# Two attention layers of a graph network on one core: index columns read in place, logits kept in PSUM, end terms copied by ScalarE

## The diff under test

POOL no longer copies index columns: each gather takes its column of `srcT` itself, and the waits for the landing of the earlier half go with the copy. The logits stay in the PSUM banks in which the transposes leave them: the target term is added in place, the edge term is added from PSUM into `X`, the leaky step writes back to PSUM, and the maximum scan and the subtraction read PSUM. The penalty mask of the maximum scan is read from SBUF (bf16) instead of a PSUM bank, so ScalarE fills two banks with masks instead of three. ScalarE makes the two copies of the end terms that VectorE made.

```diff
@@ -621,21 +621,13 @@
                     if l + half == 0:
                         pool.wait_ge(S("idx"), NSUP)
                         pool.wait_ge(S("v_over"), 16 * (NB - 1))
-                    if l + half > 0:
-                        for s in range(RS):
-                            pool.wait_ge(S(f"row{s}"), quartered(s) + ((2 * l + half) if s < RS - 1 else (l + half)) * 16 * SUP)
-                    if l > 0 and half == 0:
-                        for h in range(2):
-                            pool.wait_ge(S(f"got{h}"), halves(l - 1))
-                    pool.tensor_copy(idx[:, :], srcT[:, half * RS * SUP:(half + 1) * RS * SUP]).then_inc(S("idx"), 1)
-                    pool.wait_ge(S("idx"), NSUP + 2 * l + half + 1)
                     for s in range(RS):
                         if half:
                             pool.wait_ge(S("sum"), NSUP + 1 + l * PAIRS + (s + 1) * PPS)
                         for j in range(SUP):
                             came = S(f"got{j // (2 * TPR)}") if half and s == RS - 1 else S(f"row{s}")
                             pool.indirect_dma_start(rows[:, s, j, :], None, row_table[l],
-                                                    bass.IndirectOffsetOnAxis(ap=idx[:, s * SUP + j:s * SUP + j + 1], axis=0)).then_inc(came, 16)
+                                                    bass.IndirectOffsetOnAxis(ap=srcT[:, (half * RS + s) * SUP + j:(half * RS + s) * SUP + j + 1], axis=0)).then_inc(came, 16)
 
 
                 pool.wait_ge(S("loop_out"), 16 * (l + 1))
@@ -825,7 +817,7 @@
                         act.activation(oh16[h][:, :], oh16[h][:, :], ACT.Relu, bias=ones[:, 0:1], scale=-1.0).then_inc(S("lo_oh"), 1)
 
                 act.wait_ge(S("hw"), NG * (l + 1))
-                for i, m in enumerate((cont, contn, pen)):
+                for i, m in enumerate((cont, contn)):
                     a = act.activation(bank(4 + i)[0:Q, :], m[:, :], ACT.Copy)
                 a.then_inc(S("masks"), 1)
                 digits(0, True)
@@ -848,6 +840,11 @@
                         act.wait_ge(S("msg"), l * MSGS + n)
                     m = min(SLOTS, NSUP - n) * SUP
                     act.activation(bank(7)[:, 0:m * H].rearrange("p (t h) -> p t h", h=H), aT[:, n * SUP:n * SUP + m, :], ACT.Copy).then_inc(S("alpha"), 1)
+                    if n == 0:
+                        act.wait_ge(S("exp"), 3 + 2 * l)
+                        ends = scan_tile(2, 2).rearrange("p h c -> p (h c)").rearrange("p (c h) -> p h c", h=H2)
+                        act.activation(ends[:, 0:H, :], scan_tile(0), ACT.Copy)
+                        act.activation(ends[:, H:H2, :], scan_tile(1), ACT.Copy).then_inc(S("el"), 1)
                     if n == SLOTS:
                         act.wait_ge(S("back_in"), 32 * (l + 1))
                         act.activation(fl(nodes[0]), fl(nodes[0]), ACT.Identity, bias=vcol[:, 6 + l:7 + l]).then_inc(S("res"), 1)
@@ -1877,23 +1874,24 @@
                 V8 = scan_tile(2, 2).rearrange("p h c -> p (h c)").rearrange("p (c h) -> p c h", h=H2)
                 AD, L, X, M = (scan_tile(i) for i in range(4))
                 v.wait_ge(S("masks"), l + 1)
-                going, backing, penal = (bank(4 + i)[0:Q, :] for i in range(3))
+                lg = ps[0:Q, 0:H, :]
+                going, backing = (bank(4 + i)[0:Q, :] for i in range(2))
                 running_sum(H2, scan_tile(0, 2), lambda h: V8[:, :, h], going)
                 for h in range(H):
                     v.wait_ge(S("xT"), l * H + h + 1)
-                    i = v.tensor_tensor(X[:, h, :], bank(h)[0:Q, :], AD[:, h, :], ALU.add)
+                    i = v.tensor_tensor(lg[:, h, :], lg[:, h, :], AD[:, h, :], ALU.add)
                     if h == H - 1:
                         i.then_inc(S("held"), 1)
                     else:
                         c.did(i)
                 v.wait_ge(S("held"), l + 1)
                 v.wait_ge(S("ael_in"), 16 * (l + 1))
-                step(v.tensor_tensor(X, X, M, ALU.add))
-                step(v.scalar_tensor_tensor(X, X, 0.2, X, ALU.mult, ALU.max))
-                running_max(H, AD, lambda h: X[:, h, :], penal)
+                step(v.tensor_tensor(X, lg, M, ALU.add))
+                step(v.scalar_tensor_tensor(lg, X, 0.2, X, ALU.mult, ALU.max))
+                running_max(H, AD, lambda h: lg[:, h, :])
                 from_ends(H, M, lambda h: AD[:, h, :], backing)
                 step(v.tensor_tensor(M, M, L, ALU.max))
-                v.tensor_tensor(X, X, M, ALU.subtract).then_inc(S("xm"), 1)
+                v.tensor_tensor(X, lg, M, ALU.subtract).then_inc(S("xm"), 1)
                 v.tensor_tensor(L, L, M, ALU.subtract).then_inc(S("elm"), 1)
                 v.wait_ge(S("exp"), 2 + 2 * l)
                 running_sum(H, AD, lambda h: X[:, h, :], going)
@@ -1901,11 +1899,6 @@
                     v.wait_ge(S("wb"), 1 + l * H + h + 1)
                     v.tensor_copy(aT[:, :, h].rearrange("p (q k) -> p k q", k=TPR),
                                   bank(h)[:, 0:T].rearrange("p (k q) -> p k q", k=TPR)).then_inc(S("wT"), 1)
-                v.wait_ge(S("wT"), H * (l + 1))
-                v.wait_ge(S("exp"), 3 + 2 * l)
-                ends = scan_tile(2, 2).rearrange("p h c -> p (h c)").rearrange("p (c h) -> p h c", h=H2)
-                c.did(v.tensor_copy(ends[:, 0:H, :], AD))
-                v.tensor_copy(ends[:, H:H2, :], L).then_inc(S("el"), 1)
 
 
                 for s in range(NSUP):
```

## The computation

```python
def gat_conv(x, src, dst, edge_attr, W, att_src, att_dst, W_edge, att_edge, bias):
    # self loops are added: loop_attr is the mean of the incoming edge_attr
    src, dst = concatenate([src, loop]), concatenate([dst, loop])
    h = (x @ W).reshape(n, HEADS, C)
    a_src, a_dst = (h * att_src).sum(-1), (h * att_dst).sum(-1)
    a_edge = ((ea @ W_edge).reshape(-1, HEADS, C) * att_edge).sum(-1)
    alpha = leaky_relu(a_src[src] + a_dst[dst] + a_edge, 0.2)
    m = segment_max(alpha, dst, n)
    alpha = exp(alpha - m[dst])
    alpha = alpha / (segment_sum(alpha, dst, n)[dst] + 1e-16)
    return segment_sum(alpha[:, :, None] * h[src], dst, n).reshape(n, H) + bias
...
h = relu(layer_norm(relu_layer(x)))
g = elu(layer_norm(clip(gat_conv(h, ...) + h, -10, 10)))
g2 = elu(layer_norm(clip(gat_conv(g, ...) + g, -10, 10)))
return x + g2
```

## The kernel as it stood

| quantity | value |
|---|---|
| time, median of 3 runs | 2160.5 us (2158.78 to 2163.51) |
| the profiled execution | 2156.35 us, span 2154.3 us |
| PE busy | 1467.5 us (68%) |
| DVE busy | 1399.9 us (65%) |
| POOL busy | 1419.4 us (66%) |
| ACT busy | 670.7 us (31%) |
| chain of work that ended last | POOL 33%, PE 25%, issue 14%, DMA 12%, DVE 11%, ACT 5% |

### Profiler output for the unedited kernel

The page is one execution under the profiler, slowest core; times in us unless marked ns, Lnnn a source line. Parts: engine busy times, 40 slices in busy tenths (PEclk is TensorE's granted clock), DMA queues, the critical chain, the costliest instruction groups (busy, mean ns, idle before and its releaser), DMA issues.

```text
span 2154.3 us, 33735 instructions
## 1 busy us (share of the span) xinstructions
PE 1467.5 (68%) x9666; PEld 1097.0 (51%) x9667; DVE 1399.9 (65%) x3915; ACT 670.7 (31%) x1015; POOL 1419.4 (66%) x1501
## 2 busy tenths in 40 slices
PE   5978888878885994656631887846566405888664
PEld 2644333433342993645521777745565405777553
DVE  5836433433345979569978777736689887777457
ACT  2324333333333752357721000001477501000004
POOL 1357777777774601477778777777677777777772
PEclk9999999989897996756655999976556657999875
DMA  4987555555556752155552422221355625222211
GB/s 117 364 293 205 168 167 149 167 168 152 166 167 200 271 185 73 18 153 140 142 129 64 128 54 53 53 53 22 110 136 141 146 63 169 54 54 54 53 42 31
DMA packets 155816, 273.10 MB, mean 127 GB/s; under 512 B 31497, under 2 KB 99874, under 8 KB 147135
## 3 DMA queue, kind: packets, MB, share of 16 engines
q1 hardware_dynamic: 100658, 153.38, 22.4%
q0 software_dynamic: 53344, 114.46, 20.1%
q10 hardware_dynamic: 1722, 4.07, 0.8%
HBM read 194.33 MB, written 77.45 MB: 126 GB/s over the span
## 4 chain that ended last, share of the span: by engine, by line
POOL 33%; PE 25%; issue 14%; DMA 12%; DVE 11%; ACT 5%; SPq 1%; POOLq 0%; ACTq 0%; DVEq 0%
POOL ring L637 21%; POOL ring L566 10%; PE ps L1047 6%; PE ps L1062 5%; DMA src<-lo_d 4%; DVE ring L1917 2%; DMA ring<-kv_table,idx 2%; PE ps L1005 2%; DMA v_spill<-ring 2%; PE ps L965 2%; PE ps L936 1%; ACT oh L823 1%; PE ps L976 1%; ACT oh L825 1%; PE ps L897 1%
## 5 line engine op out<-in xcount | busy, mean ns | idle before, releaser
L637 POOL DMA_INDIRECT ring<-row_table,idx x832 | 810.8, 975 | 253.5 <-issue 249.6
L1047 PE MATMUL ps<-ring,wk 128*128 128x128 f32 x3328 | 451.7, 292 | 174.0 <-DVE wk L1928 163.6
L1047 PEld LDWEIGHTS ps<-ring,wk 128*128 128x128 f32 x3328 | 413.7, 201 | 211.7 <-issue 210.5
L566 POOL DMA_INDIRECT ring<-kv_table,idx x416 | 393.6, 946 | 128.6 <-issue 122.7
L1928 DVE TENSOR_SCALAR wk<-iota,relbT 128x256 f32<-128x256 f32 x832 | 277.0, 379 | 153.4 <-PE ps L1047 150.9
L1165 PE MATMUL ps<-A,oh 128*128 128x100 bf16 x2496 | 198.0, 262 | 131.7 <-ACT oh L825 131.3
L1165 PEld LDWEIGHTS ps<-A,oh 128*128 128x128 bf16 x2496 | 178.4, 130 | 151.1 <-issue 127.6
L1684 DVE COPY ring<-ps 8x512 f32<-8x512 f32 x103 | 69.9, 679 | 239.9 <-PE ps L965 239.9
L1850 DVE TENSOR_REDUCE weights<-wk 128x800 f32 (+1 forms) x104 | 163.3, 1570 | 0.1
L1005 PEld LDWEIGHTS ps<-ring 128*128 128x128 f32 x832 | 109.7, 206 | 101.6 <-issue 101.6
L850 ACT ACTIVATE ps<-weights 128x512 f32<-128x512 f32 (+1 forms) x8 | 4.1, 515 | 505.0 <-DVE ring L1917 505.0
(11 more groups left out here) (316 smaller groups left out, 2085.3 us busy)
## 6 DMA issues: line engine op xcount, KB each, us to landing
v_spill<-ring SPq DMA_DIRECT2D x26, 1024.0 KB
ring<-v_spill SPq DMA_DIRECT2D x26, 1024.0 KB
src<-lo_d SPq DMA_DIRECT2D x104, 256.0 KB
kv_table<-ring SPq DMA_DIRECT2D x16, 1024.0 KB, 4.4
ring<-row_table,idx POOLq DMA_INDIRECT x832, 2.6
kv_table<-node SPq DMA_DIRECT2D x8, 1024.0 KB, 5.9
ring<-kv_table,idx POOLq DMA_INDIRECT x440, 5.0
starts_d<-node SPq DMA_DIRECT2D x2, 1664.0 KB
```

Source lines behind the costliest of these rows:

```text
L566: pool.indirect_dma_start(kv_buf[h][:, j, :], None, kv_table, bass.IndirectOffsetOnAxis(ap=idx[:, h * SUP + j:h * SUP + j + 1], axis=0)).t ...
L637: pool.indirect_dma_start(rows[:, s, j, :], None, row_table[l], bass.IndirectOffsetOnAxis(ap=idx[:, s * SUP + j:s * SUP + j + 1], axis=0)) ...
L1047: mm = pe.matmul(acc[:, ds(block * P + half * P, P)], onehot[:, half * P:(half + 1) * P], row, start=False, stop=True, skip_group_check=True)
```

## Timing with the edit

Change in run time: -0.67%.

The changed kernel takes 2144.76 us (median of 6 runs, 2143.03 to 2149.38) against 2160.12 us (6 runs, 2157.12 to 2163.51) for the kernel before, timed beside it. The ratio is 0.9933, 95% interval 0.9923 to 0.9944, which is 14.5 us less (12.1 to 16.6 us). The profiled execution has a span of 2143.4 us against 2154.3 us, 10.9 us less. The profiled execution of the kernel before took 2156.35 us, less than any of its six timed runs, so the traces show less of a gain than the times do.

A forecast was written before the change was run, and what follows sets the result against it. The prediction took POOL's gathers to bound both attention layers. Index copies (5.6 us) and stretched gathers (5.4 us a layer, some 11 us) summed to 16 to 17 us saved, giving 2144 us, range 2137 to 2152 us.

The forecast's parts named there:

- GpSimd's row of gathers: Both attention layers: POOL's 416 back-to-back gathers a layer, 975 ns each, bound the kernel; VectorE's own time there is hidden.
- the copies of end terms: Each attention layer: moving both copies to ScalarE ends the stretch of the 4.04 us gather beside them, saving 3.1 us a layer.
- the subtraction of the maximum: Each attention layer: with logits in PSUM, the 2.02 us gather beside this operation loses its stretch, saving 1.1 us a layer.
- The index copies: POOL in both layers: dropping the copies and the waits for landing rows saves 5.6 us in all.
- landing wait and copy between halves: POOL between a layer's halves: 1.69 us waiting for the last rows and 0.43 us copying go, saving 2.1 us a layer.
- the copy ahead of each layer: POOL at each layer's start: dropping the index copy saves another 0.7 us or so.
- strongest way to a slower kernel: All 832 gathers: reading the wider index tile adds 0.04 us each, 33 us, about 2177 us; slower by over 0.2%: chance 0.04.
- The logits in PSUM: Both layers' logit stage: gathers beside the edge addition and the subtraction lose their stretches, 1.2 and 1.1 us a layer.
- the edge addition: Each attention layer: with logits in PSUM, the 2.14 us gather beside this operation loses its stretch, saving 1.2 us a layer.

## Afterwards

### Why the prediction was right, and where its terms were off

The prediction gave 2144 us (2137 to 2152 us), faster; the kernel takes 2144.8 us. Point by point:

**GpSimd's row of gathers is the bound: right, and shown.** The prediction held that GpSimd (POOL), which issues 416 gathers in each attention layer, sets the end of the layer and that VectorE's own time is hidden. A gather takes 0.94 us with 0.30 us of issue before the next, and GpSimd hardly idles from the first to the last. Work added on VectorE, which put the first weighted sums of each layer 7.5 us later (the end terms laid out by operations that read PSUM, 3.83 us each) left the time at the changed kernel's: ratio to the kernel before 0.9933 in both. So VectorE's own time there is hidden, up to these 7.5 us, and its operations cost time by what they do to the gathers beside them.

**The main cause: the copies of end terms left VectorE.** While VectorE made the two copies from SBUF to SBUF, the gather beside them took 4.04 us instead of 0.94 us, in each layer. The prediction put 2 x 3.1 = 6.2 us on it. With only these copies put back on VectorE, the kernel took 0.9980 of the time before instead of 0.9933: some 10 us of the 14.5 us gained hang on them (roughly 7 to 13 us by the two intervals). Of that, 6.1 us lie in the first halves of the gathers (269.23 and 269.84 us against 266.80 and 266.13 us), as forecast. Where the other 4 us lie is not shown for the kernel: in that kernel's profiled execution, the longest of its nine, the second halves were 4.4 us longer, through the small stretches of the point on phase below, which the prediction didn't have. It is not the amount of work: done by VectorE in an operation with a PSUM operand, each for 3.83 us, or by ScalarE for 3.92 and 4.11 us, the same end terms leave the gathers at 0.94 to 0.95 us. That VectorE's operands decide is shown by the subtraction of the maximum, the same operation with one input moved to PSUM, whose gather went from 2.02 to 0.94 us; for the end terms the operation changed as well.

The Trainium skill states this rule in "SBUF — State Buffer", section "SBUF: two separate sides". VectorE and GpSimd share a pair of SBUF ports, and an fp32 copy from SBUF to SBUF, or an operation with two SBUF inputs against a GpSimd operation that reads SBUF, takes the pair from GpSimd for the whole instruction if it starts first, while ScalarE has ports of its own. The 4.03 us beside the copies and the 0.94 us beside the operations with a PSUM input agree; but by the profile the gather had started 0.04 us before the first copy, and was held all the same.

**The index copies: the wait went as forecast, much of its worth did not.** The prediction counted 2.1 us a layer for the landing wait and copy between halves and 0.7 us for the copy ahead of each layer, 5.6 us in all. The gaps between the two halves of a layer's gathers did fall by 2.11 and 2.24 us; the copy ahead of a layer was worth 0.34 us (0.65 us between two gathers became 0.31 us). But reading the index columns directly, alone, made the kernel only 2.4 us faster (ratio 0.9989, 0.9980 to 0.9998). In the profiled executions the second halves' gathers took 1.5 and 2.5 us longer, which gave back most of what the gaps had won; in the changed kernel, with all parts of the change, they took 1.2 and 0.3 us longer. The prediction's strongest way to a slower kernel was a gather 0.04 us longer for reading its column from the wider index tile. It did not occur: an ordinary gather takes 0.94 us in both.

**The logits in PSUM: the term was too large.** The prediction counted 1.2 us a layer at the edge addition and 1.1 us at the subtraction of the maximum, 4.6 us in all. The logits in PSUM alone gave 2.8 us (ratio 0.9987, 0.9978 to 0.9996), and the first halves became only 0.6 us shorter each. At the edge addition about 0.9 us went, in both layers: gathers of 2.75 and 2.02 us became one of 2.95 us and one of ordinary length, and 2.14 and 2.02 us became 2.37 us and an ordinary one. At the subtraction nothing went. Before, the gathers beside the three operations in a row (maximum, subtraction, last subtraction) took 2.02, 2.02 and 1.90 us; with the middle one reading PSUM they take 2.02, 0.94 and 2.98 us. The freed gather ended early, the next one met the start of the last subtraction and waited through all of it. The step that failed is to price each stretched gather by itself: one freed gather moves all that follow against the VectorE operations, and a stretch depends on where in the operation a gather starts (0.12 us after its start: 2.98 us; 1.2 us after: 1.90 us). Both of these gathers end 0.82 us after the operation does, and so, to 0.01 us, does every gather in the six traces that starts during one of these 2.3 us operations with two SBUF inputs. The times alone would allow the forecast 4.6 us, which lies just inside the interval; the rows don't.

**Phase, which the prediction left out.** In the second half of a layer VectorE first takes groups of 16 tiles every 10.0 to 10.2 us, and eight gathers take 10.0 us, so a group keeps its place against the gathers for many groups. Where a group's multiplication by weights started 0.53 us into a gather, the gather took 0.94 us; where it started 0.18 us into it, right behind operations that build selection matrices from SBUF, the gather took 1.08 us. The first place is that of most groups of the second layer in the kernels before and after, the second that of 15 of 19 such groups in the kernel with only the index columns changed. What decides which place it is was not tried. Each kernel has one trace, and runs of one kernel lie over 6 us apart, so it may change from one execution to the next.

**The total: near, in part by luck.** The forecast of 16 to 17 us came near the measured 14.5 us with its parts off in both directions: about 10 us for the copies (6.2 forecast), 2.4 us for the index columns (5.6 forecast) and 2.8 us for the logits (4.6 forecast). With the copies left on VectorE, the other two parts together gave 4.3 us (2.2 to 6.5 us), where the prediction had 10.2 us. The direction and the main mechanism were understood; that the errors cancelled was not foreseen.

### What to carry to other kernels

When a row of indirect DMAs issued by GpSimd sets the end, price a VectorE change by the gathers beside each operation and not by VectorE's busy time: a 4 us pair of copies that delayed nothing on VectorE cost 3.1 us a layer directly, and work with a PSUM operand that put VectorE 7.5 us behind cost nothing. Look first for copies from SBUF to SBUF, and give them to ScalarE or give them a PSUM operand; between two operations that hold gathers up, a freed one may give nothing, since the last of them sets where the gathers go on. Removing a wait can shift the phase of two periodic streams, so compare the stretch behind it too before counting the wait as won.

### What the runs showed of the hardware that was not expected

- Two copies from SBUF to SBUF in a row held one gather for both (4.03 us; it ended 0.12 us after the second copy), while three operations in a row with two SBUF inputs held one gather each (2.02, 2.02 and 1.90 us; each ended 0.82 us after its operation, the first two while the next one ran).
- An operation of 104x2048 f32 with a PSUM and an SBUF input, writing with a stride of eight elements, took VectorE 3.83 us, where one that wrote in order took 2.29 us and the copy with the same stride 2.01 us.
- The stream of gathers (eight in 10.0 us) and VectorE's stream of groups held a fixed offset: 0.53 us for 16 and 19 groups on end, 10.0 us apart, in the kernels before and after, and 0.18 us for up to eight on end, 10.12 us apart, with only the index columns changed. The second costs the gathers 0.14 us a group more.
